# Two causal self attentions in one core: mask as a matrix product, softmax by head out of PSUM, values stationary in column tiles, the two batches interleaved

### What does this kernel compute?

```python
def L0_attn(x):                                   # 16 heads of 32
    q, k, v = (proj(w, b) for w, b in ((wq, bq), (wk, bk), (wv, bv)))
    q, k = apply_rope(q, cos, sin), apply_rope(k, cos, sin)   # adjacent pairs
    att = jnp.einsum('bhtd,bhsd->bhts', q, k) / np.sqrt(32)
    att = jax.nn.softmax(jnp.where(causal, att, -1e10), axis=-1)
    y = jnp.einsum('bhts,bhsd->bhtd', att, v)     # back to (B, T, 512)
    return jnp.einsum('btc,oc->bto', y, wp) + bp

def L1_attn(x):                                   # 16 heads of 64, no bias, no rope
    w = jnp.einsum('bhtd,bhzd->bhtz', q, k) * 64 ** 0.5
    w = jax.nn.softmax(jnp.where(causal, w, -jnp.inf), axis=-1)
    return jnp.einsum('bhtz,bhzd->bthd', w, v).reshape(2, 128, 1024) @ linear_m1

x = x + L0_attn(layernorm(x))                     # and later
x = x + L1_attn(layernorm(x))
```

### Which lines change?

Both self attentions are written anew. The layer norm moves into their own block and goes batch by batch. TensorE puts the mask into PSUM ahead of each score tile as a product of an identity and the mask (float32r, rounded by GpSimd), and walks the heads in another order, so that neighbours lie in different row groups and banks. VectorE takes the negated maximum of a bank, ScalarE one exponential per head with its sum, and VectorE and GpSimd multiply the exponentials by the reciprocal of the sum, half of the banks each. The values are the stationary operand, in column tiles, so that the output arrives transposed. In self attention 0 the two batches are interleaved, bias rows of q and k are float32r products, and the constant bv @ wp + bp is computed once and added to the residual. In self attention 1 the value projections stand behind the scores. The lines that go are those of the function above; these are the core of those that come:

```diff
+            for n in ("sa0_bias", "sa0_bp", "sa0_bv", "sa0_rc", "sa0_rs"):
...
+        def spot(h):
+            n = (h % per) * KA + h // per
             return n // 4, (n % 4) * P
+        def after(b):
+            return b if layer == 0 else 1 - b
...
+        @block.gpsimd
+        def _(pool):
+            pool.tensor_copy(ident_r[:], ident[:]).then_inc(s["rounded"], 1)
+            pool.wait_ge(env["small_in"], 16 * 5)
...
+            pool.tensor_copy(mask_r[:], env["causal"][:]).then_inc(s["rounded"], 1)
...
+            if layer == 0:
+                pool.memset(ones[:], 1.0).then_inc(s["rounded"], 1)
+                pool.wait_ge(w_in, 16 * w_count)
+                pool.wait_ge(s["rounded"], 3)
+                pool.tensor_copy(bv_wide[:], bv[:].unsqueeze(2).broadcast_to([P, KD, P])).then_inc(s["rounded"], 1)
...
+                pool.tensor_copy(bias_r[:], bias[:]).then_inc(s["rounded"], 1)
...
+                pool.tensor_copy(ones_r[:], ones[:]).then_inc(s["rounded"], 1)
...
+                pool.tensor_tensor(bias_r[32:33, :], bias[32:33, :], bias_r[32:33, :],
+                                   ALU.subtract).then_inc(s["rounded"], 1)
...
+            for b in range(NB):
+                for n in (1, 3):
+                    pool.wait_ge(s["recip"], 4 * b + n + 1)
+                    if b or n > 1:
+                        pool.wait_ge(s["scaled_pool"], 2 * b + n // 2)
+                    part_of = sc[:, b, n * D:(n + 1) * D].rearrange("p (h t) -> p h t", h=4)
+                    pool.tensor_tensor(part_of, part_of, rden[:, b, 4 * n:4 * n + 4].unsqueeze(2)
+                                       .broadcast_to([P, 4, P]), ALU.mult).then_inc(s["scaled_pool"], 1)
...
         @block.tensor
         def _(pe):
+            def turn_norm(b):
+                pe.wait_ge(s["ln"], b + 1)
...
+            def constant():
+                pe.wait_ge(w_in, 16 * w_count)
+                pe.wait_ge(s["rounded"], 4)
+                pe.matmul(bk[0][:, 3, :], ones_row[:], bp[:], start=True, stop=False)
+                for k in range(KD):
+                    ins = pe.matmul(bk[0][:, 3, :], bv_wide[:, k, :], wp[:, k, :], start=False, stop=(k == KD - 1))
+                ins.then_inc(s["const"], 1)
+            def project_rows(b, m):
+                if m == 0:
+                    pe.wait_ge(s["T_out"], b + 1)
+                    pe.wait_ge(s["rounded"], 7)
+                if m < 2:
+                    pe.matmul(bk[b][:, m, :], ones_r[:], bias_r[:, m * D:(m + 1) * D], start=True, stop=False)
+                for k in range(KD):
+                    ins = pe.matmul(bk[b][:, m, :], normed_T[:, k, b * P:(b + 1) * P], (wq, wk, wv)[m][:, k, :],
+                                    start=(m == 2 and k == 0), stop=(k == KD - 1))
+                ins.then_inc(s["proj"], 1)
...
+            def project_values(b, m):
+                pe.wait_ge(s["exped"], 4 * (2 * b + m) + 4)
+                for k in range(KD):
+                    ins = pe.matmul(bk[0][:, 2 * b + m, :], normed_T[:, k, b * P:(b + 1) * P],
+                                    wv[:, k, m * D:(m + 1) * D], start=(k == 0), stop=(k == KD - 1))
+                ins.then_inc(s["proj"], 1)
+            def scores(b):
                 if layer == 0:
+                    pe.wait_ge(s["qkT_out"], 2 * b + 2)
                     pe.wait_ge(s["v_out"], b + 1)
+                    pe.wait_ge(s["const_added"], NB)
                 else:
+                    pe.wait_ge(s["rounded"], 2)
                     pe.wait_ge(s["qkT_out"], 8)
+                for n in range(4):
+                    pe.matmul(bk[b][:, n, :], ident_r[:], mask_r[:], start=True, stop=False, skip_group_check=True)
+                for h in range(H):
+                    bank, col = spot(h)
                     r = slice((h % per) * dh, (h % per + 1) * dh)
                     ins = pe.matmul(bk[b][:, bank, col:col + P], qT[r, h // per, b * P:(b + 1) * P],
+                                    kT[r, h // per, b * P:(b + 1) * P], start=False, stop=True, skip_group_check=True)
+                ins.then_inc(s["score"], 1)
+            def turn_scores(b, n):
+                if n % 2 == 0:
+                    pe.wait_ge(s["scaled_dve"], 2 * b + n // 2 + 1)
+                else:
+                    pe.wait_ge(s["scaled_pool"], 2 * b + n // 2 + 1)
+                if layer == 1:
+                    if b == 0:
+                        pe.wait_ge(s["exped"], 16 + 4 * n + 4)
+                    else:
+                        pe.wait_ge(s["v_out"], n + 1)
+                for c in range(4):
+                    ins = pe.transpose(bk[after(b)][:, n, c * P:(c + 1) * P],
+                                       sc[:, b, n * D + c * P:n * D + (c + 1) * P], ident[:])
+                ins.then_inc(s["pT"], 1)
+            def weigh(b):
+                pe.wait_ge(s["pT_out"], 4 * b + 4)
+                pe.wait_ge(s["v_out"], NW * (b + 1))
+                for g in range(KA):
+                    for r in range(per):
+                        h = g * per + r
+                        bank, col = spot(h)
+                        ins = pe.matmul(bk[after(b)][r * dh:(r + 1) * dh, g // 4, (g % 4) * P:(g % 4 + 1) * P],
+                                        v[:, b, h * dh:(h + 1) * dh], pT[:, b, bank * D + col:bank * D + col + P],
+                                        start=True, stop=True, tile_position=(0, r * dh), skip_group_check=True)
                 ins.then_inc(s["pv"], 1)
+            def project_out(b):
                 for k in range(KA):
+                    if k == 0 and layer == 0:
+                        pe.wait_ge(s["aT_dve" if b == 0 else "aT_act"], 1)
+                    elif k == 0:
+                        pe.wait_ge(s["aT_dve"], b + 1)
+                        pe.wait_ge(env["sa1_wp_in"], 16)
+                    elif k == 4:
+                        pe.wait_ge(s["aT_act"], b + 1)
+                    ins = pe.matmul(bk[after(b)][:, 2, :], attn_T[:, k, b * P:(b + 1) * P], wp[:, k, :],
+                                    start=(k == 0), stop=(k == KA - 1))
                 ins.then_inc(s["y"], 1)
+            if layer == 0:
+                constant()
+                turn_norm(0)
+                turn_norm(1)
+                for m in range(3):
+                    project_rows(0, m)
+                turn_rows(0)
+                project_rows(1, 0)
+                scores(0)
+                project_rows(1, 1)
+                project_rows(1, 2)
+                turn_rows(1)
+                for n in range(4):
+                    turn_scores(0, n)
+                scores(1)
+                weigh(0)
+                project_out(0)
+                for n in range(4):
+                    turn_scores(1, n)
+                weigh(1)
+                project_out(1)
+            else:
+                turn_norm(0)
+                turn_norm(1)
+                pe.wait_ge(w_in, 16 * w_count)
+                pe.wait_ge(s["T_out"], NB)
+                project_cols(0)
+                project_cols(1)
+                scores(0)
+                scores(1)
+                for b in range(NB):
+                    for m in range(NW):
+                        project_values(b, m)
+                for b in range(NB):
+                    for n in range(4):
+                        turn_scores(b, n)
+                weigh(0)
+                weigh(1)
+                project_out(0)
+                project_out(1)
...
+            def exps(b, n):
+                act.wait_ge(s["top"], 4 * b + n + 1)
+                for c in range(4):
+                    at = 4 * n + c
+                    act.activation(sc[:, b, at * P:(at + 1) * P], bk[b][:, n, c * P:(c + 1) * P], ACT.Exp,
+                                   bias=neg[:, b, at:at + 1], accum_out=den[:, b, at:at + 1]).then_inc(s["exped"], 1)
...
             if layer == 0:
                 for b in range(NB):
+                    keep_values(b, 0)
+                    keep_rows(b)
+                    for n in range(4):
+                        exps(b, n)
+                act.wait_ge(s["pv"], 2)
+                act.activation(attn_T[:, :, P:2 * P], bk[1][:, 0, :].rearrange("p (k t) -> p k t", k=KA),
+                               ACT.Copy).then_inc(s["aT_act"], 1)
             else:
                 for m, dst in enumerate((qT, kT)):
                     for n in range(4):
                         act.wait_ge(s["qkT"], 4 * m + n + 1)
+                        act.activation(dst[:, 2 * n:2 * n + 2, :], bk[m][:, n, :].rearrange("p (k t) -> p k t", k=2),
+                                       ACT.Copy, scale=(scale if m == 0 else 1.0)).then_inc(s["qkT_out"], 1)
                 for n in range(4):
+                    exps(0, n)
+                for m in range(NW):
+                    keep_values(0, m)
+                    exps(1, 2 * m)
+                    exps(1, 2 * m + 1)
+                for m in range(NW):
+                    keep_values(1, m)
```

(196 more changed lines are left out.)

88 lines of the change are left out of this document (28 added, 60 removed).

### What did one profiled run look like?

How to read it: one execution, slowest core, us unless ns; L and a number is a source line. 1 busy time by engine, 2 the same in 40 slices (tenths; PEclk the granted TensorE clock), 3 DMA queues, 4 the chain that set the end, 5 groups by cost and what they waited for, 6 DMA issues and landing times. The chain is left out here.

```text
span 1337.9 us, 22881 instructions
## 1 busy us (share of the span) xinstructions
PE 1240.4 (93%) x9706; PEld 988.1 (74%) x9706; DVE 688.8 (51%) x1138; ACT 526.2 (39%) x786; POOL 203.8 (15%) x164
## 2 busy tenths in 40 slices
PE   5899999999999999887857999797799999999998
PEld 4678888888788888534524666576598999999997
DVE  3555455453735333426136886305476566656663
ACT  3343323232433222113106998313364444444442
POOL 1133444332434433400000000000000000000000
PEclk9899999999999999987766999897899999999999
DMA  7110101010100102240041334120044444444440
GB/s 269 56 41 17 54 7 49 1 48 1 48 1 17 38 28 101 74 189 0 0 160 62 128 128 172 34 111 1 32 189 189 189 189 188 188 188 188 188 158 16
DMA packets 27584, 124.97 MB, mean 93 GB/s; under 512 B 2525, under 2 KB 2781, under 8 KB 16999
## 3 DMA queue, kind: packets, MB, share of 16 engines
q1 hardware_dynamic: 27496, 123.70, 24.5%
HBM read 123.16 MB, written 0.52 MB: 92 GB/s over the span
## 5 line engine op out<-in xcount | busy, mean ns | idle before, releaser
L632 POOL TENSOR_TENSOR norm_both<-norm_both,prob 128x512 f32<-128x512 f32 x120 | 156.6, 1305 | 150.0 <-DVE prob L441 142.5
L57 PE MATMUL mo_h_ps<-mo_x_hi,mo_w_hi 128*128 128x256 f32 x512 | 146.2, 286 | 2.1 <-DVE mo_x_lo L1482 2.1
L59 PE MATMUL mo_h_ps<-mo_x_hi,mo_w_lo 128*128 128x256 f32 x512 | 146.1, 285 | 0.0
L58 PE MATMUL mo_h_ps<-mo_x_lo,mo_w_hi 128*128 128x256 f32 x512 | 146.1, 285 | 0.0
L564 ACT ACTIVATE prob<-u_ps 128x512 f32<-128x512 f32 x128 | 66.1, 605 | 178.8 <-PE u_ps L718 178.8
L424 DVE TENSOR_TENSOR turned<-k_ps,tabs 128x512 f32<-128x512 f32 x32 | 22.1, 690 | 203.5 <-PE k_ps L59 203.5
L1436 DVE TENSOR_TENSOR mo_w_lo<-w_raw,mo_w_hi 128x2048 fp32r<-128x2048 f32 x32 | 73.3, 2292 | 73.7 <-ACT mo_w_hi L1385 73.7
L57 PE MATMUL k_ps<-ctx_hi,wk_hi 128*128 128x512 f32 x256 | 105.3, 411 | 3.7 <-DVE wk_lo L412 3.7
L57 PE MATMUL u_ps<-wv_hi,ctx_hi 128*128 128x512 f32 x256 | 103.0, 402 | 3.2 <-ACT prob L564 1.9
L59 PE MATMUL k_ps<-ctx_hi,wk_lo 128*128 128x512 f32 x256 | 102.4, 400 | 0.0
L57 PEld LDWEIGHTS mo_h_ps<-mo_x_hi,mo_w_hi 128*128 128x128 f32 x512 | 99.5, 194 | 3.7 <-DVE mo_x_lo L1482 2.5
(11 more groups left out here) (241 smaller groups left out, 2347.4 us busy)
## 6 DMA issues: line engine op xcount, KB each, us to landing
w_raw<-in_w SPq DMA_DIRECT2D x64, 1024.0 KB, 6.0
ctx_raw<-in_ctx_rows SPq DMA_DIRECT2D x8, 1024.0 KB, 5.6
x_k<-in_ctx_T SPq DMA_DIRECT2D x8, 1024.0 KB, 7.1
x_val<-in_ctx_heads SPq DMA_DIRECT2D x8, 1024.0 KB, 5.0
tabs<-in_rot_tabs SPq DMA_DIRECT2D x8, 512.0 KB, 3.4
vals<-in_wq_rows SPq DMA_DIRECT2D x4, 512.0 KB, 7.1
ctx_raw<-in_wo SPq DMA_DIRECT2D x1, 2048.0 KB
x_mask<-in_mask SPq DMA_DIRECT2D x2, 1024.0 KB, 9.0
```

The source lines that it names most:

```text
L57: pe.matmul(out, w_hi, x_hi, start=start, stop=False)
L58: pe.matmul(out, w_hi, x_lo, start=False, stop=False)
L59: return pe.matmul(out, w_lo, x_hi, start=False, stop=stop)
L632: ins = pool.tensor_tensor(to, to, src, ALU.add)
```

### How long did it take before?

| | |
|---|---|
| median of 3 runs | 1337.77 us |
| the profiled execution, its time | 1339.65 us |
| its span | 1337.9 us |
| TensorE busy, share of the span | 1240.4 us, 93% |
| VectorE, ScalarE, GpSimd busy | 688.8, 526.2, 203.8 us |
| mean granted clock of TensorE | 0.95 of full speed |
| self attention 0: layer norm starts, first projection starts, next layer norm starts | 575.5, 581.9, 662.0 us |
| self attention 1: layer norm starts, first projection, first value projection, next layer norm starts | 860.3, 866.8, 897.5, 958.1 us |
| ScalarE in the masked cross attention: activation of 128x128, read of its accumulator | 0.28, 0.19 us |
| GpSimd product of 128x512 (L632) | 1.31 us |
| VectorE maxima of 128x2048 (L998) | 2.29 us |

### What was expected?

TensorE sets the pace but waits for a softmax VectorE works off batch by batch. Self attention 1 saves 12 us (7.6 + 3.6 + 2.8 - 3 + 1), self attention 0 saves 22: together 34, so 1304 us, between 1296 and 1315.

### Did it help?

Change in run time: -3.6%.

| | before | after |
|---|---|---|
| median | 1337.86 us (1337.08 to 1338.95, 4 runs) | 1290.18 us (1288.85 to 1291.84, 4 runs) |
| ratio to the kernel before | | 0.9644, 95% interval 0.9627 to 0.9660 |
| profiled execution, span | 1337.9 us | 1289.1 us (time 1290.84 us) |
| TensorE busy | 1240.4 us | 1206.2 us |
| mean granted clock | 0.95 | 0.967 |

The two layers account for 28.4 + 19.7 = 48.1 us of the 48.8 by which the spans differ. The other layers move by 1.4 us or less each.

The account below looks back on a forecast made before the run.

Parts of the forecast that it names:

- the wait between scores and value products: Self attention 1: TensorE idles about 7.6 us there for the softmax; value projections would now cover it, a 7.6 us gain.
- the value products 3.6 forecast: Self attention 1: in column tiles, 4.4 us for both batches instead of 8.0, entered in the sum as 3.6.
- the output transposes: Self attention 1: the transposes of the output and their waits go, saving 2.8 us.
- the mask products: Self attention 1: eight products that bring in the mask add about 2 us.
- the later score start: Self attention 1: the scores start later, which costs 1 us.
- the layer norm and block change: Self attention 1: two missing block changes and the split layer norm give 1 us.
- Only 7.4 us of transposes lie between: Self attention 1: between scores (911.3 us, taking 6.4) and value products (932.7), all but about 7.6 us idle is transposes.
- The scores were kept at 6.4 us: Self attention 1: the prediction gave the scores 6.4 us and listed no saving on them.
- the 8 and 14 us: Self attention 0: batch 0's scores out about 8 us after its 11.6 us, at 606; second scores end near 620.
- The last stretch: Self attention 0, after the second scores: exposed softmax 7 us, then transposes, value products and output projection 8 us; last sum at 638.
- the strongest way to a slower kernel: Both layers: finer waits keep TensorE at half clock, adding some 34 us; 1342 us in all; chance of slower 0.04.
- nothing behind the layers would take the gain back: After both self attentions: nothing depends on when they end except the layers themselves, so the gain should reach the end.

### Why the direction was right and the size wrong

The kernel was forecast at 1304 us, 34 us faster, in a range of 1296 to 1315; it takes 1290.18, 47.7 us faster.

**The main cause of the gain is the value products.** With the values stationary in column tiles, where before the transposed exponentials were stationary in full width, the products of self attention 0 fall from 10.6 to 2.2 us and those of self attention 1 from 8.0 to 3.9, the output needs no transposes, and the clock stays up behind them. Put back alone in the changed kernel the old form costs 20 us; the new form alone in the kernel before brings 21 us (with the multiplication by the reciprocals left out). Next comes the order of the work, 13.5 us: with all stages run for both batches TensorE waits for the exponentials again and falls to half clock. Then the order of the heads in the scores, 8 us. These figures are each uncertain by 5 to 6 us, and they overlap: with all three undone 34 us of the 47.7 are lost, and 14 stay with the new softmax, the layer norm and the bias.

**Self attention 1, forecast 12 us, measured 19.7.** Six of the terms were right within 0.5 us: the wait between scores and value products, forecast as a gain of 7.6 us and measured so; the value products 3.6 forecast, 4.1 measured; the output transposes 2.8 and 2.3; the mask products minus 2 and minus 2.2; the later score start minus 1 and minus 0.8; the layer norm and block change 1 and 1.1. Three terms were missing. "Only 7.4 us of transposes lie between" took the transposes of the exponentials as a fixed cost. They had run at half clock, in a stretch with a mean granted clock of 0.60, and cost 3.6 us once TensorE did not wait: 3.8 us. The scores were kept at 6.4 us, but neighbours in different row groups and banks overlap, and they take 4.0: 2.4 us. The first projections lost less to the cold clock: 1.4 us. Together 7.6, which is the miss within 0.1. The last of the three is luck and not the change: with the same code up to there the first projection took 15.45 us in the changed kernel, but 17.02 with the old value products put back and 16.99 with the work stage by stage.

**Self attention 0, forecast 22 us, measured 28.4.** The first projection was expected 10.5 us behind the layer norm's first instruction and came at 11.0; the product that computes the constant bias takes 7.5 us there, and with 1.4 us of new bias rows it stands for 10.3 us of old ones. From there to the end of the first scores 19.5 to 20 us were forecast and 17.6 measured, from there to the end of the second scores 14 and 12.0. The same two rows are in these stretches: the scores of a batch take 1.17 us instead of 2.56, and in the second stretch 16 transposes 1.91 instead of 3.68. How the 8 and 14 us were made up the forecast does not say, so the split stays open. The last stretch, a softmax of 7 us and 8 us of work, was added to 620 us as 638 where it makes 635, and 638 against 661 was taken as 22 where it is 23: slips of 4 us together. Without them the forecast would have been 26 us here and 1300 us in all, still 10 us above the measured time. The last stretch measured 16.5 us, 1.5 more than the 15 that its terms give.

**The failed step** is thus that the transposes, read at half clock, and the scores, read at one order of the heads, were carried into a kernel that has neither that clock nor that order: 7.4 us kept where 3.6 were measured, and 6.4 where 4.0 were. The prediction named the clock and gave it the opposite role: the strongest way to a slower kernel was that finer waits would keep TensorE at half clock through both layers. The granted clock of self attention 0 rose from 0.76 to 0.94 and that of self attention 1 from 0.88 to 0.96. How much of that is waits alone was tried by filling the waits of the kernel before with products that nobody reads: it became 3 us faster, not the 11 forecast, because its clock fell again inside its own value products without any wait.

**That nothing behind the layers would take the gain back** was right: the layer with the signs of a weight takes 1.1 us more, the masked cross attention 1.4 less, the experts 0.7 more.

### What carries over to other kernels?

Before a row's duration goes into a sum, read the granted clock of its stretch. If it ran at half clock, and the change removes the wait or the products around it, carry the row at both levels: 16 transposes took 3.68 us at one and 1.91 at the other. A product whose moving side is narrow, a head of 32 or 64, is worth turning round: stationary in a column tile with 128 columns moving, it was 3.5 and 1.8 times cheaper here, gave the output already transposed, and spared what followed. Where heads use a part of the rows, issue neighbours into different row groups and banks. And compare a stage that the change does not touch between traces before its difference is counted: here the clock alone moved one by 1.6 us.

### What did the runs show of the hardware?

- In the kernel before with its waits filled, the granted clock fell from 1.00 to 0.52 within 64 full-width value products that move 32 columns each, with TensorE busy 2.50 of 2.50 us ahead of the fall and 2.40 of 2.40 behind it. In the kernel before itself it rose at 637.4 us, 1 us into these products, and fell at 640.8 inside them; with the same work in column tiles it rose at 637.8 and stayed up through both output projections. In 64 full-width products that move 64 columns each, in the changed kernel with that form put back, it stayed at 1.00. A busy share from the profile thus does not tell whether the clock will hold.
- In self attention 0, 32 value passes took 3.76 us in full width at full clock and 1.08 us in four column tiles; in self attention 1, 64 took 7.26 and 3.95 us in two; the two operands change places as well. "TensorEngine Tiling (Array Packing)" of the Trainium skill, Theoretical Speedup, gives up to 4 times and up to 2 times for these sizes; the traces show 3.5 and 1.8.
- An exponential of 128x128 out of PSUM with its bias and its sum costs ScalarE 0.34 us from one to the next, steady over a batch, as was estimated (0.33).
- With scores bank by bank single executions lay between 1294 and 1303 us, those of the changed kernel between 1289 and 1292. The fastest had a mean granted clock of 0.969, the other three 0.962 to 0.963; the one trace explains 2.6 us by the clock in the last projection, and where the rest lies is open.
- The same code ahead of it left the first projection of self attention 1 at 15.43 to 15.45 us in three traces and at 16.99 and 17.02 in two: the clock rose 8.2 us behind the layer norm's first instruction in the one group and 11.4 in the other.
